# Eight of thirty weight chunks prepared during the early shared slots of a mixture-of-experts kernel, with 13 early tiles in place of 11

### What is the reference?

```python
# x: 16 x 256 tokens of D=512 -> T=32 tiles of 128 tokens; E=8 experts, top 2, inner size 352
h = x @ W.T + s_b * ((x @ A_b.T) @ B_b.T)            # one low-rank adapter per batch row
shared = (silu(h @ Ws_gate) * (h @ Ws_up)) @ Ws_down  # inner size 704: two halves of 352
scores = softmax(h @ W_router); vals, idx = top_k(scores, 2)
y_e    = (silu(h @ We_gate[e]) * (h @ We_up[e])) @ We_down[e]
out    = x + shared + sum over the two picked e of vals * y_e   # all float32
```

### What does the change do?

Of the 30 weight chunks, 22 (the shared ones first, then the experts) stay in the 32 steps; eight are summed, scaled and split in early slots 7 to 24. All chunks land in two buffers. The maximum over partitions that scales a chunk is taken by GpSimd for the first 22 and by a matmul with ones for the other eight. The first shared slot needs only the first six chunks, and its tiles of h are loaded before the steps end. There are 13 early tiles (26 early slots) and 19 late tiles (38 late slots); the routing work is spread over early slots 1 to 11 (its places at slot 8; before: slot 4). In the late stage GpSimd takes one early tile with each late tile for 12 tiles, then late tiles alone; the last late tile gets its routed rows before the last two slots, and SyncE stores it. The logits take 8 matmuls of 16 columns in place of 12 of 8.

```diff
-    S1T = 11
-    LEAD = 8
+    S1T = 13
...
+        Q1 = 22
+        FIRST = 7
+        def chunk(q):
+            return q % 3, (E, E + 1, *range(E))[q // 3]
+        sum_step = {q: 3 * (q // 2) - 1 + q % 2 for q in range(Q1)}
+        sum_slot = {q: FIRST + 4 * ((q - Q1) // 2) + q % 2 for q in range(Q1, QN)}
+        sum_slot[QN - 1] += 2
...
@@ tensor
-            for c in range(24, T + 3):
-                step(c)
-            pe.wait_ge(s_wfree, QN)
+            for c in range(-2, T):
+                step(c)
+            transpose_h(T - 2)
+            router(T - 3)
+            pe.wait_ge(s_wfree, 6)
             gate_up_high(Slot(0), None)
             gate_up_low(Slot(0), None)
+            transpose_h(T - 1)
+            router(T - 2)
...
+                if s and s.c < N1:
+                    for q in due(sum_slot, s.c - 1):
+                        total_w(q)
@@ scalar, beside the early slots
+                for q in due(sum_slot, c - 2):
+                    split_w(q)
+                for q in due(sum_slot, c):
+                    sum_w(q)
@@ vector, beside the early slots
-                if c == 4:
+                if c == 8:
                     route_places()
...
+                for q in due(sum_slot, c - 1):
+                    scale_w(q)
+                for q in due(sum_slot, c - 2):
+                    low_w(q)
@@ gpsimd, beside the late slots
-            with pool.Fori(0, S1T - 1) as i:
-                round_(i, True)      # late fetch, early fetch, late sum, late fetch, early sum, late sum
-            if rounds > S1T - 1:
-                with pool.Fori(S1T - 1, rounds) as i:
-                    round_(i, False)
-            sum_late(T - S1T - 1)
+            with pool.Fori(0, (S1T - 1) // 2) as i:
+                for k in range(2):
+                    fetch_late(k + 1, i)
+                    fetch_early(k + 1, i)
+                    sum_late(k, i)
+                    sum_early(k + 1, i)
+            last = T - S1T - 1
+            for k in range(S1T - 1, last):
+                fetch_late(k + 1)
+                if k + 1 == last:
+                    add_before(last)
+                sum_late(k)
@@ sync
+            sp.wait_ge(s_acc, 2 * T)
+            sp.dma_start(out_rows[T - 1], acc[:, (T - 1) % 2, :]).then_inc(s_last, 16)
```

More of the change, by code:

```diff
@@ L92, in adaln_moe_kernel @@
         scale_c = sb("scale_c", [P, 2], F32)
+        small = sb("small", [P, 16], F32)
+        fsm = sb("fsm", [P, 4], F32)
+        ones32 = sb("ones32", [P, P], F32)
+        stage = sb("stage", [P, KH * D], F32)
+        ht = sb("ht", [P, 2, 2, KD, P], F16)
+        cg = sb("cg", [P, NS], F32)
+        cu = sb("cu", [P, NS], F32)
+        cd = sb("cd", [P, NS], F32)
+        cy = sb("cy", [P, NS], F32)
         actx = ExitStack()
-        stage = sb("stage", [P, 2, KH * D], F32, actx)
         cw = sb("cw", [P, KD, 2, D], F16, actx)
@@ L118, in adaln_moe_kernel @@
         actx.close()
[L120 to L129, removed]
+        stage_late = wd[:, E - 1, :, :, :].rearrange("p k a d -> p (k a d)").bitcast(F32)
+        w_src = wd[:, 0:2, :, :, :].rearrange("p e k a d -> p (e k a d)").bitcast(F32)
+        hin = stage[:, 0:2 * D].bitcast(F16).rearrange("p (b a d) -> p b a d", b=2, a=2)
+        part = stage[:, 2 * D:3 * D]
+        act = sb("act", [P, H], F32)
+        a16 = sb("a16", [P, 2, H], F16)
+        at = sb("at", [P, 2, 2, KH, P], F16)
+        acc = sb("acc", [P, 2, D], F32)
+        idx = sb("idx", [P, 2], I32)
+        posb = sb("posb", [P, 6], I32)
         route = sb("route", [P, 3072], F32)
         iota_j = sb("iota_j", [P, ET], F32)
[L132 to L140, removed]
         meta = sb("meta", [P, ET, 4], F32)
@@ L249, in tval, with due @@
             return c + k if i is None else c + k + i * per
[L251 to L254, removed]
         QN = 3 * EX
[L258 to L266, removed]
+        Q1 = 22
[5 more added lines that the diff above has]
+        sum_slot[QN - 1] += 2
+        assert sum_step[Q1 - 1] + 1 <= T - 1 and sum_slot[QN - 1] + 2 < N1 - 1 and Q1 % 2 == 0
+        def due(table, when):
+            return [q for q in table if table[q] == when]
         class Slot:
@@ L304, in straight @@
                 do(Slot(c), Slot(c - 1) if c else None)
-                if after and c < LEAD:
+                if after and c < N1:
                     after(c)
@@ L312, in loop @@
                         do(Slot(c, i), prev)
-            for start, end, per, lead in ((0, N1, 4, LEAD), (N1, N2, 2, 3), (N2, NS, 4, 3)):
+            for c in range(N1):
+                straight(c)
+            for start, end, per, lead in ((N1, N2, 2, 3), (N2, NS, 4, 3)):
                 for c in range(start, start + lead):
@@ L330, in col, with landing @@
             return table[:, n:n + 1] if isinstance(n, int) else table[:, ds(n, 1)]
[L332 to L345, removed]
+        def landing(q):
+            return stage_late if q % 2 == 0 and q != QN - 1 else stage
@@ L346, in w_views, with landed @@
+        def landed(q):
+            kind = q % 3
+            return s_wld[kind], (q // 3 + 1) * (32 if kind == DOWN else 16)
+        def w_views(q, half):
+            kind, e = chunk(q)
             k, n = (KH, D) if kind == DOWN else (KD, H)
-            dst = w[:, e, :, half, :] if isinstance(e, int) else \
-                w[:, ds(e, 1), :, half, :].rearrange("p a k n -> p (a k) n")
-            return dst, landing(c)[:, 0:k * n].rearrange("p (k n) -> p k n", k=k)
+            return (wg, wu, wd)[kind][:, e, :, half, :], landing(q)[:, 0:k * n].rearrange("p (k n) -> p k n", k=k)
@@ L352, in _, with spare_rows @@
+        def spare_rows(q):
+            return landing(q)[HR:P, (KH - 1) * D:KH * D]
         @block.sync
         def _(sp):
[L354 to L361, removed]
@@ L368, in _, with load_x @@
[L368 to L385, removed]
+            def load_x(t):
+                if t >= 2:
+                    sp.wait_ge(s_xlo, t - 1)
+                sp.dma_start(xrow[:, t % 2, :], x_rows[t]).then_inc(s_xld[t % 2], 16)
@@ L386, in load_w @@
+            def load_w(q):
+                kind, e = chunk(q)
+                if q >= 2:
+                    sp.wait_ge(s_wfree, q - 1)
+                if e >= E:
                     half = e - E
@@ L389, in load_w @@
                 else:
-                    src = [we_gate, we_up, we_down][kind]
-                    src = src[e] if i is None else src[ds(e, 1)].rearrange("a r n -> (a r) n")
-                dst, signal = landing(c), landed(c, i)[0]
+                    src = [we_gate, we_up, we_down][kind][e]
+                dst, signal = landing(q), s_wld[kind]
                 if kind == DOWN:
@@ new lines, in _ @@
+            sp.dma_start(lmask[:, :].bitcast(I32), adapter_idx.partition_broadcast(P)).then_inc(s_pin, 16)
+            for c in range(KD):
+                sp.dma_start(
+                    w_src[:, KD * D + D + c * P:KD * D + D + (c + 1) * P].rearrange("p (a r) -> p a r", a=NA),
+                    lora_b[:, c * P:(c + 1) * P, :].rearrange("a p r -> p a r")).then_inc(s_pin, 16)
+            load_x(1)
+            load_w(0)
+            load_w(1)
+            for c in range(-2, T):
+                for q in due(sum_step, c - 2):
+                    load_w(q + 2)
@@ L417, in step @@
                 if 2 <= c + 4 < T:
-                    load_x(c + 4, i)
+                    load_x(c + 4)
                 if 0 <= c - 1 < T:
-                    store_h(c - 1, i)
-                if 0 <= c - 3 < T:
-                    store_ht(c - 3, i)
-            for c in range(-2, 6):
-                step(c)
[L426 to L431, removed]
+                    store_h(c - 1)
@@ new lines, in _ @@
+                if c == T - 3:
+                    for b in range(2):
+                        sp.wait_ge(s_hts[b], 16 * ((T - 6) // 2))
+                    sp.dma_start(ht[:, 0, :, :, :].rearrange("p a k n -> p (a k n)"), ht_tiles[0]).then_inc(s_htd[0], 16)
+                    sp.dma_start(ht[:, 1, :, :, :].rearrange("p a k n -> p (a k n)"), ht_tiles[1]).then_inc(s_htd[1], 16)
+                if 0 <= c - 3 < T:
+                    store_ht(c - 3)
+            store_h(T - 1)
+            for t in range(T - 3, T):
+                store_ht(t)
+                if t == T - 3:
+                    load_w(Q1 + 1)
@@ L462, in store_y @@
                 sp.dma_start(dst, yout[:, s.par, :]).then_inc(s_yst[s.par], 16)
-            for t in range(T - 2, T):
-                store_ht(t, None)
-            sp.wait_ge(s_wfree, QN - 1)
-            for b in range(2):
-                sp.wait_ge(s_hts[b], 16 * (T // 2))
-            load_ht(Slot(0))
-            sp.wait_ge(s_rt, T)
-            sp.wait_ge(s_ch, 1)
+            sp.wait_ge(s_h, T)
             for t in range(2):
                 load_acc(Slot(2 * t))
-            sp.wait_ge(s_wfree, QN)
-            load_ht(Slot(2))
-            load_ht(Slot(4))
-            store_part(Slot(1))
```

(231 more changed lines are left out.)

296 lines of the change are left out of this document (120 added, 176 removed).

### Where does the old version spend its time?

The page is one execution under the profiler, slowest core; times in us unless marked ns, Lnnn a source line. Parts: engine busy times, 40 slices in busy tenths (PEclk is TensorE's granted clock), DMA queues, the critical chain, the costliest instruction groups (busy, mean ns, idle before and its releaser), DMA issues. The chain is left out here.

```text
span 1086.2 us, 24274 instructions
## 1 busy us (share of the span) xinstructions
PE 1017.6 (94%) x7587; PEld 625.3 (58%) x7588; DVE 558.7 (51%) x1431; ACT 544.1 (50%) x747; POOL 349.4 (32%) x494
## 2 busy tenths in 40 slices
PE   4999999589995999999999999999999999999993
PEld 3666666355663666666666666666665555555551
DVE  5799997478453333333333333333335555546552
ACT  3799998433332455555555555555553333333331
POOL 1110000005774111112111211121105776777772
PEclk8999999699998999999999999999999999999996
DMA  5688887312223222222222222222224454445440
GB/s 135 217 271 281 272 284 250 124 39 61 69 77 50 66 77 88 87 77 77 90 84 77 82 91 78 77 87 87 77 97 137 145 170 149 145 161 174 147 155 29
DMA packets 71416, 134.21 MB, mean 124 GB/s; under 512 B 14440, under 2 KB 24824, under 8 KB 71384
## 3 DMA queue, kind: packets, MB, share of 16 engines
q1 hardware_dynamic: 54888, 86.68, 24.1%
q0 software_dynamic: 16496, 47.10, 14.7%
HBM read 86.81 MB, written 46.94 MB: 123 GB/s over the span
## 5 line engine op out<-in xcount | busy, mean ns | idle before, releaser
L1311 PE MATMUL ps<-wg,low 128*128 (+1 forms) x1080 | 327.1, 315 | 4.4 <-issue 4.4
L1311 PE MATMUL ps<-wu,low 128*128 (+1 forms) x1080 | 326.8, 315 | 0.0
L1357 PE MATMUL ps<-wd,at 128*128 (+3 forms) x1215 | 287.7, 382 | 0.9 <-ACT at L802 0.9
L1148 DVE SCALAR_TENSOR_TENSOR low<-ps,cu,low 128x352 f32<-128x352 f32 x135 | 78.8, 584 | 396.0 <-ACT low L809 395.8
L811 ACT ACTIVATE low<-low,fsm 128x352 f16<-128x352 f32 x135 | 79.3, 588 | 251.4 <-DVE fsm L846 251.4
L1357 PEld LDWEIGHTS ps<-wd,at 128*128 128x128 f16 (+1 forms) x1215 | 117.5, 98 | 132.4 <-issue 11.2
L802 ACT ACTIVATE at<-ps 128x768 f16<-128x768 f16 x135 | 109.3, 810 | 154.4 <-PE ps L1340 154.4
L1318 PE MATMUL ps<-wu,low 128*128 (+1 forms) x540 | 163.6, 314 | 0.0
L1318 PE MATMUL ps<-wg,low 128*128 (+1 forms) x540 | 163.6, 314 | 0.0
L1311 PEld LDWEIGHTS ps<-wg,low 128*128 128x128 f16 x1080 | 106.1, 98 | 61.8 <-issue 4.4
L1311 PEld LDWEIGHTS ps<-wu,low 128*128 128x128 f16 x1080 | 106.3, 98 | 57.0
(11 more groups left out here) (172 smaller groups left out, 1168.9 us busy)
## 6 DMA issues: line engine op xcount, KB each, us to landing
y_dram<-route SPq DMA_DIRECT2D x71, 256.0 KB, 2.0
wu<-in_x_dram SPq DMA_DIRECT2D x32, 256.0 KB, 4.4
h_dram<-h SPq DMA_DIRECT2D x32, 256.0 KB, 2.3
ht_dram<-hturn SPq DMA_DIRECT2D x32, 256.0 KB, 2.5
low<-ht_dram SPq DMA_DIRECT2D x32, 256.0 KB, 3.4
acc<-in_x_dram SPq DMA_DIRECT2D x32, 256.0 KB, 3.5
stage<-in_L_ffn_We_gate_dram SPq DMA_DIRECT2D x8, 704.0 KB, 4.5
stage<-in_L_ffn_We_up_dram SPq DMA_DIRECT2D x8, 704.0 KB, 4.5
```

Source lines behind the costliest of these rows:

```text
L1148: V.scalar_tensor_tensor(out=act[:, :], in0=p_u[s.par], scalar=col(cu, s.n), in1=act[:, :], op0=ALU.mult, op1=ALU.mult).then_inc(s_a, 1)
L1311: pe.matmul(dst[s.par], ht[s.hpar][:, HI, k, :], weights(w, s, e, k, wh), start=(k == 0 and wh == HI), stop=False)
L1357: mm = pe.matmul(p_y[prev.par], at[0:rows, prev.par, a_, k, :], weights(wd, prev, e, k, b_)[0:rows], start=(m == 0), stop=(m == len(parts) ...
```

### What were the times without the change?

| what | value |
|---|---|
| median of 3 runs | 1086.68 us (1086.66 to 1087.35) |
| profiled execution, its own time | 1088.31 us |
| its span | 1086.2 us |
| TensorE busy | 1017.6 us, 94% |
| VectorE / ScalarE / GpSimd busy | 51% / 50% / 32% |
| last accumulate of VectorE | starts at 1071.79 us |
| last output issued by GpSimd | 1074.52 us |
| mean granted TensorE clock | 0.971 of full speed |

### What did the forecast say?

TensorE bounds the steps, early and routed slots, with GpSimd equally full late; 1021 us plus 11 accumulates and a 2 us bubble, less lookahead, gives 1077 against 1071.79; less 2.5 for the store, about 2 us more: 1088.5 us, range 1076 to 1100.

### What happened to the run time?

The edit cost 2.2% of the run time.

The changed kernel takes 1111.3 us (median of 4 runs, 1108.1 to 1115.32) against 1087.01 us before: a ratio of 1.0215, 95% interval 1.0194 to 1.0236. It is slower by 24 us. The profiled execution has a span of 1111.5 us (before: 1086.2); TensorE is busy 92% of it, and its mean granted clock is 0.979.

The account below looks back on a forecast made before the run.

Parts of the forecast that it names:

- That start moves to about 191.: First slot: starts where the last h product ends, about 191 us in place of 208.68, some 17 us earlier.
- Some 8 us of stalls, about 350 us.: Early stage's end: 191 plus 26 slots of 5.83 us plus some 8 us of stalls, about 350 us.
- The routed stage therefore starts within 3 us of where it did.: Routed stage's start: scatter chain, places near 252 us and 100 us to first routed transposes, keeps it within 3 us.
- GpSimd needs 15.4 us per pair, TensorE 11.7, and two accumulators join them.: Late stage: GpSimd's early-plus-late pairs set the pace through two buffers; tile 14 starts accumulating near 1021 us.
- With the pipeline's two slots of lookahead taken off at 1077.: Late stage's end: near 1087 us, or 1077 after subtracting two slots of lookahead, against 1071.79 before.
- 2 us for the last bubble: End of late stage: 2 us added for the last slot's bubble after 11 accumulates at 5.83 us.
- The new last store saves some 2.5 us.: Kernel's end: the new last store was to save some 2.5 us.
- The other side: Late stage: GpSimd runs late without holding TensorE; its own 245 us from 821 end near 1078. Faster outcome given 0.35.

### Why was the prediction right in direction and wrong in size?

(The routed stage lies between the early and the late shared tiles; in the late stage GpSimd adds routed rows to both kinds.) The prediction gave 1088.5 us, with 1076 to 1100; measured were 1111.3. It held that the first slot would start 17 us earlier, that the routed stage would nevertheless start within 3 us of where it did, that GpSimd's pairing of early and late tiles would eat what the late stage loses in slots, and that the sum is a loss of 2 us.

**The main cause of the measured 24 us** is two new losses of about equal size. One is the late stage: with GpSimd taking an early tile with each of the first 12 late tiles, it hands back an accumulator every 15.6 us, where TensorE would make a late tile in 11.7; the stage, from GpSimd's first fetch to VectorE's last accumulate, lasts 266.2 us in place of 250.5 although it has four slots fewer. With the same GpSimd work spread over two of three late tiles, and nothing else changed, the kernel took 1091.7 us. The other is the routed stage's start, at 370.4 us in place of 352.4 (at 366.5 in two kernels that differ from it only behind this point): with the eight chunks left out of the early slots the start was at 356.6 and the kernel took 1098.5 us. With both at once it took 1080.4 us. Against the two stands a tail, from the last accumulate to the end, that is 8.9 us shorter.

- **"That start moves to about 191."** The first slot was to start where the last h product ends. It started at 194.9, 3.9 us later: the last product ended at 192.6, and transposes, logits and a wait of 1.0 us for ScalarE still stand before the slot.
- **"Some 8 us of stalls, about 350 us."** This term, given without a row, was mis-sized: beyond 26 slots of 5.83 us the early stage took 14.6 us. With the chunks TensorE left the early slots at 361.1 us (357.1 in the two kernels with the same early slots), without them at 343.4, so the chunks alone cost 14 to 18 us. Of these, 9.8 are TensorE's waits for the chunks' sums; after the two longest, its granted clock was 0.59 (275 to 281 us) and 0.72 (305 to 311 us). A chunk's load stands in SyncE's queue behind a tile's load of x and was issued 6.3 to 8.8 us after its buffer was free; ScalarE, working in order, waited up to 5.3 us for it, and the TensorE matmul that takes the place of GpSimd's maximum (it sums over the partitions) waited for ScalarE. The prediction gave the chunks no place in the queues of the engines.
- **"The routed stage therefore starts within 3 us of where it did."** This step failed outright: the stage started 18 us later. It took the 100 us from the first scatter to the first routed transposes for the only bound, with the scatter "near 252". The first scatter came at 255.8, and from there it was 114.6 us: TensorE was through with the early slots only at 361.1, and the gather waited for the last pass over the last chunk, whose buffer the gathered rows share. With the rows in a memory of their own the kernel took 1103.2 us, 8.1 less.
- **GpSimd needs 15.4 us per pair, TensorE 11.7, and two accumulators join them.** This was right, to 0.2 us. The prediction put the first accumulate of late tile 14 near 1021 us; it came at 1039.9, and 18.5 of the 18.9 us are GpSimd's later start (839.8 for 821.3). That the chain could be started from 850.25, the third late tile in the kernel before, was luck: in that kernel's late stage VectorE never waited for an accumulator's x. In the changed one the third late tile is the first to wait for its x, 0.8 us.
- **"With the pipeline's two slots of lookahead taken off at 1077."** This step failed by 10 us. Eleven accumulates of 5.83 us and 2 us for the last bubble are 66 us, and from 1039.9 to the last accumulate at 1105.95 it is 66.05; in the kernel without the early sums, where VectorE waited for no x, the same eleven took 65.6. That the 2 us fit is luck: the last three accumulates together lose nothing (8.5, 5.2 and 3.7 us), and the 2 us are the slot behind the wait, 7.9 us long at half the clock. There was no lookahead to take off: VectorE works in order, so while it waits to accumulate one tile it does not split the activations of the next slot, and TensorE stands 5.3 us with it.
- **"The new last store saves some 2.5 us."** This term was mis-sized. From the last accumulate to the end it was 14.4 us before and 5.6 after, a saving of 8.9: GpSimd's last store was issued 2.7 us after the last accumulate before, and 6.2 us ahead of it after.
- **The other side** (GpSimd late without holding TensorE, 1078 us) did not come about in the changed kernel; only where GpSimd's order was evened did the end follow GpSimd's own work, 243 us from its first fetch.

The forecast's own terms give 2.7 us more than before (1077 - 1071.79 - 2.5), not 2. The last accumulate came 29 us later than its 1077: 18.5 for the later routed start, 10 for the lookahead and 0.4 for the pace. The tail, 6.4 us shorter than forecast, gave part of it back. Against the kernel before, with measured terms: 18.1 (later routed start) + 0.4 (routed stage) + 15.7 (late stage) - 8.9 (tail) = 25.3 us of span.

### What carries over to other kernels?

A kernel that balances two engines over a stage (here 32 tiles of GpSimd's work beside 38 slots of TensorE's) loses when the slower stream is bunched, even if its total hardly changes; look how many buffers stand between the two, and what each engine waits for in order, before a lookahead is counted. When work moves to a later stage, list every buffer that it shares with that stage's own data: a wait on "the last chunk" can gate the next stage. And look where a load stands in its queue: here it was issued 6 to 9 us after its buffer was free. Leaving a part out on the chip, alone and with another, showed here that two losses were separate (32.4 us expected of both, 30.9 measured).

### What was not expected of the hardware?

The end of the program follows GpSimd's last transfer at a nearly fixed distance. In the kernel before, GpSimd's last output is issued at

```profile
1074.52 0.56 POOL L638 DMA_DIRECT2D out_dram<-acc  x1 [0.57 <-POOL acc L634]
```

and the span ends 11.7 us later, at 1086.2. In the changed kernel it is 1099.76 and 1111.5, again 11.7; with the even order 1078.66 and 1090.4, with the chunks left out 1086.16 and 1097.9, with both 1068.46 and 1080.2, with the rows apart 1090.67 and 1102.4: 11.7 in each; with the early sums left out it was 11.2 (1049.55 and 1060.7). A store that SyncE issues needs less: in this last run SyncE's is issued at 1058.20, 2.5 us before the end. So the last store of the changed kernel, at 1106.72 from SyncE, falls within the 11.7 us behind GpSimd's last store, with which a tail shorter by 8.9 us and not by 2.5 agrees. The transfer itself is a small part of the 11.7 us: the median from issue to landing of these GpSimd stores is 2.4 us. The Trainium skill's page "DMA: Bandwidth & Descriptors" (section on the anatomy of one DMA on the GpSimd path) gives 2.0 us plus the bytes at 436 KB per us, an estimate of 2.6 us for 256 KB, with which the trace agrees; what fills the rest no run here shows.

VectorE's small operations wait for GpSimd's adds. Two of them, on one column, took 0.22 us (L804) and 0.16 us (L1133) in the routed stage. Beside GpSimd's 512-column adds in the changed kernel's late stage 25 of them took 0.35 to 1.92 us, and each of the 25 ended 0.01 to 0.03 us after an add did:

```profile
1041.92 1.92 DVE L804 SCALAR_TENSOR_TENSOR fsm<-scale_c,fsm 128x1 int32<-128x1 f32 x1
1042.54 1.27 POOL L597 TENSOR_TENSOR route<-route 128x512 f32<-128x512 f32 x1
1043.89 1.26 POOL L600 TENSOR_TENSOR acc<-acc,route 128x512 f32<-128x512 f32 x1
1044.03 1.14 DVE L1133 TENSOR_TENSOR cy<-fsm,cd 128x1 f32 x1
```

These two alone make 2.7 us of TensorE's wait of 5.26 us up to 1045.72. From 856 to 1035 us GpSimd set the pace all the same.

The granted TensorE clock fell after some of the waits and not after others: of the ten of 1.9 us or more between 856 and 1050 us it fell after six, one of them 2.14 us long, and stayed at 1.00 after one of 2.55. After the longest, the 5.26 us of idle up to 1045.72 us, it was 0.50 of full speed, the lower of its two levels (1.2 of 2.4 GHz), in the next five us, as the windows view of the changed kernel shows:

```profile
1035.00:1040.00 5.00, 5.00 (x32) 2.81 (x31) 0.10 (x1) 1.33 (x2) 3.61 (x6) 1.00 0.52 155
1040.00:1045.00 5.00, 0.46 (x4) 0.10 (x1) 4.76 (x7) 0.59 (x1) 4.37 (x4) 0.91 0.52 159
1045.00:1050.00 5.00, 4.28 (x18) 2.32 (x19) 1.61 (x4) 1.36 (x2) 3.31 (x7) 0.50 0.34 71
```
